# A q/k buffer for each half, 128-row bias terms, and the projections taken out of PSUM one head later

### What is the reference?

```python
def attention(encoded, decoded):               # encoded = ctx, decoded = layernorm(x)
    q = decoded @ Wq.T + bq
    k = encoded @ Wk.T + bk
    v = encoded @ Wv.T + bv                    # each split into 16 heads of 16
    attn = softmax(q @ k^T)                    # per head, not scaled
    z = attn @ v                               # heads put together again
    return layernorm(z + decoded) * gamma + beta

def ffn(x):                                    # x = layernorm of the residual stream
    logits = x @ gate_weight.T                 # 8 experts
    gates = logits * (logits >= kth_smallest(logits, 4 * 256 * 6))
    h = gelu(x @ w1.T + b1); y = h @ w2.T + b2 # per expert
    return sum_over_experts(y * gates)

x = x + attention(ctx, layernorm(x))
x = x + ffn(layernorm(x))
```

### What does the change do?

`qk_hi` and `qk_lo` become one buffer for each half, and the ScalarE copy of a half waits for the stacking DMAs of the same half one batch earlier. The bias terms of the projections are matmuls over 128 rows, zero but for the first ones, where they were over 8 rows (q, k) and 2 rows (v). On ScalarE and VectorE the copies of the projections come one slot later, on TensorE the second projection one slot and the transposes of `xhat2` two slots later; the rows of the norms on ScalarE come one slot later. `gamma` and `beta` are kept once and read with a broadcast, and `xhat2` and `lgT` lie in the tile `zT`, with waits for it.

```diff
     gate_lo = sb("gate_lo", [P, KC, P], F32R)
-    gamma = sb("gamma", [P, TB, D])
-    beta = sb("beta", [P, TB, D])
+    gamma, beta = (sb(n, [P, 1, D]) for n in ("gamma", "beta"))
     b_qk = sb("b_qk", [P, 2, KC])
     b_parts = sb("b_parts", [P, 2, 2, KC], F32R)
-    qk_bias = sb("qk_bias", [4 * KC, P], F32R)
-    v_bias = sb("v_bias", [2, D], F32R)
-    pick = sb("pick", [4 * KC, 2 * KC], F32R)
-    one = sb("one", [2, 1], F32R)
+    qk_bias = sb("qk_bias", [P, P], F32R)
+    v_bias = sb("v_bias", [P, D], F32R)
+    pick = sb("pick", [P, 2 * KC], F32R)
+    one = sb("one", [P, 1], F32R)
     tiny = sb("tiny", [P, 1])
...
-    qk_hi, qk_lo = (sb(n, [P, 2, S], F32R) for n in ("qk_hi", "qk_lo"))
+    qk_hi, qk_lo = ([sb(f"{n}{h}", [P, 2, S], F32R) for h in range(2)] for n in ("qk_hi", "qk_lo"))
     qk_stk = [sb(f"qk_stk{h}", [P, UH, 2, S], F32R) for h in range(2)]
...
     u = sb("u", [P, TB, D])
-    xhat2 = sb("xhat2", [P, TB, D])
-    lgT = sb("lgT", [P, S])
+    xhat2 = zT
+    lgT = zT[:, 0, :]
...
         for name, dst in (("gamma", gamma), ("beta", beta)):
-            sp.dma_start(dst[:], io[name]).then_inc(b_loaded, 16)
+            sp.dma_start(dst[:], io[name][:, 0:1, :]).then_inc(b_loaded, 16)
         sp.wait_ge(const_set, 1)
...
             wait(sp, s_full, head(n - 1, h, UH))
-            sp.dma_start(qk_stk[h][0:DH, :, :, :].bitcast(F32), qk_hi[:].bitcast(F32)).then_inc(stacked[h], 16)
+            sp.dma_start(qk_stk[h][0:DH, :, :, :].bitcast(F32), qk_hi[h][:].bitcast(F32)).then_inc(stacked[h], 16)
             for row, i, src in ((1, 0, qk_hi), (1, 1, qk_lo), (2, 0, qk_lo), (2, 1, qk_hi)):
                 sp.dma_start(qk_stk[h][row * DH:(row + 1) * DH, :, i, :].bitcast(F32),
-                             src[:, i, :].bitcast(F32)).then_inc(stacked[h], 16)
+                             src[h][:, i, :].bitcast(F32)).then_inc(stacked[h], 16)
...
         pool.memset(gate_raw, 0.0).then_inc(gate_set, 1)
+        pool.memset(qk_bias[:].bitcast(F32), 0.0)
+        pool.memset(v_bias[:].bitcast(F32), 0.0).then_inc(bias_zero, 1)
         for h in range(2):
...
                 alone(pool, pool_passed)
-                pool.tensor_tensor(u[:], u[:], gamma[:], ALU.mult)
-                pool.tensor_tensor(tiles, tiles, beta[:], ALU.add).then_inc(xb_ready, 1)
+                pool.tensor_tensor(u[:], u[:], gamma[:].to_broadcast([P, TB, D]), ALU.mult)
+                pool.tensor_tensor(tiles, tiles, beta[:].to_broadcast([P, TB, D]), ALU.add).then_inc(xb_ready, 1)
                 wait(pool, xb_ready, p2 + 1)
...
             wait(act, qk_full, 2 * n + h + 1)
-            wait(act, stacked[1 - h], 16 * STACK_DMAS * (n + h))
-            act.activation(qk_hi[:], turn, ACT.Copy).then_inc(qk_hi_ready, 1)
+            wait(act, stacked[h], 16 * STACK_DMAS * n)
+            act.activation(qk_hi[h][:], turn, ACT.Copy).then_inc(qk_hi_ready, 1)
...
             wait(act, z_full, 2 * b + h)
+            wait(act, lg_full, b - 2)
+            wait(act, x2T_full, b + h - 2)
             act.activation(zT[:], pv, ACT.Identity, bias=tiny[:, 0:1]).then_inc(zT_ready, 1)
...
                         copy_z(p, 1)
-                    if at == (1, 0) and live(1):
+                    if at == (1, 1) and live(1):
                         keep_v(n)
...
                         residual(p)
-                    if at == (0, 5) and live(1):
+                    if at == (0, 6) and live(1):
                         qk_high(n, 0)
...
                         wait(act, lg_full, p3)
-                        act.activation(lgT[:], back[:, 0, :], ACT.Copy).then_inc(lgT_ready, 1)
+                        wait(act, z_full, cap(2 * b, 2 * B))
+                        act.activation(lgT, back[:, 0, :], ACT.Copy).then_inc(lgT_ready, 1)
                     if at == (1, 2) and live(0):
                         copy_z(b, 0)
-                    if at == (1, 3) and live(1):
+                    if at == (1, 4) and live(1):
                         qk_high(n, 1)
-                    if at == (1, 4) and live(-2):
+                    if at == (1, 5) and live(-2):
                         wait(act, in_root_done, ROOT_STEPS * (b - FIRST + 1))
                         wait(act, x2T_full, p2)
+                        wait(act, z_full, cap(2 * b + 1, 2 * B))
+                        wait(act, lg_full, b - 2)
                         alone(act, act_passed)
                         normalise(xhat2, lambda i: tile_of(x1, p2, i), FFN_IN, xhat2_ready)
-                    if at == (1, 6) and live(-1):
+                    if at == (1, 7) and live(-1):
                         wait(act, after_root_done, ROOT_STEPS * b)
...
                         normalise(u, lambda i: t[:, i, :], AFTER, u_ready)
-                    if at == (1, 5) and live(2):
+                    if at == (1, 6) and live(2):
                         wait(act, in_root_done, ROOT_STEPS * (b - FIRST + 1))
...
         split = {side: b_parts[:, side, :, :] for side in (0, 1)}
-        v_hi, v_lo, v_low = u[0:2, 1, :], xhat2[0:2, 0, :], xhat2[0:2, 1, :]
+        u2 = xres
+        v_hi, v_lo, v_low = u[0:2, 1, :], u2[0:2, 0, :], u2[0:2, 1, :]
         dve.tensor_copy(split[0], b_qk[:])
         dve.tensor_copy(v_hi.bitcast(F32R), u[0:2, 0, :])
-        dve.tensor_tensor(pick[:], ident[0:4 * KC, 0:2 * KC], ident[0:4 * KC, 2 * KC:4 * KC], ALU.add).then_inc(bias_split, 1)
+        dve.tensor_tensor(pick[:], ident[:, 0:2 * KC], ident[:, 2 * KC:4 * KC], ALU.add).then_inc(bias_split, 1)
         dve.wait_ge(tiny_set, 1)
...
         dve.wait_ge(bias_split, 3)
-        dve.scalar_tensor_tensor(v_bias[:], v_hi, ident[0:2, 0:1], v_low, ALU.mult, ALU.add)
+        dve.wait_ge(bias_zero, 1)
+        dve.scalar_tensor_tensor(v_bias[0:2, :], v_hi, ident[0:2, 0:1], v_low, ALU.mult, ALU.add)
         dve.wait_ge(bias_turned, 1)
-        dve.tensor_copy(qk_bias[:], back[0:4 * KC, 0, 0:P]).then_inc(bias_set, 1)
+        dve.tensor_copy(qk_bias[0:4 * KC, :], back[0:4 * KC, 0, 0:P]).then_inc(bias_set, 1)
         dve.wait_ge(const_set, 1)
...
             wait(dve, qk_hi_ready, 2 * n + h + 1)
-            dve.tensor_tensor(qk_lo[:], turn, qk_hi[:].bitcast(F32), ALU.subtract).then_inc(qk_lo_ready, 1)
+            dve.tensor_tensor(qk_lo[h][:], turn, qk_hi[h][:].bitcast(F32), ALU.subtract).then_inc(qk_lo_ready, 1)
...
                         norm_z(p, 1)
-                    if (h, j) == (0, 5) and live(1):
+                    if (h, j) == (0, 6) and live(1):
                         qk_low(n, 0)
...
                         statistics(AFTER, lambda i: t[:, i, :], after_stat_done)
-                    if (h, j) == (1, 3) and live(1):
+                    if (h, j) == (1, 4) and live(1):
                         qk_low(n, 1)
...
             three(turn[:, 0, :], [((w_hi["q"][:, c, half], w_lo["q"][:, c, half]), (xT_hi[:, c, :], xT_lo[:, c, :])) for c in range(KC)],
-                  [(qk_bias[:], pick[:, h:h + 1].to_broadcast([4 * KC, S]))])
+                  [(qk_bias[:], pick[:, h:h + 1].to_broadcast([P, S]))])
             three(turn[:, 1, :], [((w_hi["k"][:, c, half], w_lo["k"][:, c, half]), (ctx_hi[:, c, :], ctx_lo[:, c, :])) for c in range(KC)],
-                  [(qk_bias[:], pick[:, KC + h:KC + h + 1].to_broadcast([4 * KC, S]))]).then_inc(qk_full, 1)
+                  [(qk_bias[:], pick[:, KC + h:KC + h + 1].to_broadcast([P, S]))]).then_inc(qk_full, 1)
...
                 last = three(turn[:, i, :], [((ctx_hi[:, c, tok], ctx_lo[:, c, tok]), (w_hi["v"][:, c, :], w_lo["v"][:, c, :])) for c in range(KC)],
-                             [(one[:].to_broadcast([2, P]), v_bias[:])])
+                             [(one[:].to_broadcast([P, P]), v_bias[:])])
             last.then_inc(v_full, 1)
...
                         values(n)
-                    if (h, j) == (1, 1) and live(1):
+                    if (h, j) == (1, 2) and live(1):
                         wait(pe, v_raw_ready, n + 1)
...
                         attend(b, 0, 1)
-                    if (h, j) == (1, 5) and live(-2):
+                    if (h, j) == (1, 7) and live(-2):
                         wait(pe, xhat2_ready, p2 + 1)
```

More of the change, by code:

```diff
@@ L135, in attention @@
     z_stored = [sem(f"z_stored{h}") for h in range(2)]
-    bias_split, b_parts_set, bias_turned, bias_set, tiny_set = (sem(n) for n in (
-        "bias_split", "b_parts_set", "bias_turned", "bias_set", "tiny_set"))
+    bias_zero, bias_split, b_parts_set, bias_turned, bias_set, tiny_set = (sem(n) for n in (
+        "bias_zero", "bias_split", "b_parts_set", "bias_turned", "bias_set", "tiny_set"))
     gate_set, const_set, in_root_done, after_root_done, xb_ready, x1_ready, v_pos_done, v_ready, ctx_hi_done, ctx_ready = (sem(n) for n in (
```

### What does the profiler show before the change?

One profiled execution on the slowest core, in us unless ns is written; L12 is line 12 of the kernel. 1 busy time (PEld: TensorE's weight loads), 2 busy tenths in 40 slices (PEclk: granted clock), 3 DMA queues, 4 the chain that ended last, 5 costly groups with the idle time before them and its releaser, 6 DMA issues.

```text
span 2000.3 us, 37132 instructions
## 1 busy us (share of the span) xinstructions
PE 1897.0 (95%) x12939; PEld 1662.9 (83%) x12939; DVE 1152.6 (58%) x2280; ACT 688.5 (34%) x1301; POOL 390.3 (20%) x681
## 2 busy tenths in 40 slices
PE   4999999998499999999999999999999999999998
PEld 3776777776288989999999999999999999999997
DVE  4888888888377564444444444454444444444444
ACT  2667766766322222222222222222222222222222
POOL 4354555554300031100110110011011001100000
PEclk9999999999599999999999999999999999999999
DMA  4665656664100110010000001000100100000000
GB/s 86 87 93 85 92 87 98 81 92 62 54 2 0 42 44 1 0 43 1 0 21 22 1 0 42 1 0 0 43 1 0 42 1 0 0 1 12 21 21 32
DMA packets 75833, 65.53 MB, mean 33 GB/s; under 512 B 38138, under 2 KB 66916, under 8 KB 73700
## 3 DMA queue, kind: packets, MB, share of 16 engines
q1 hardware_dynamic: 75748, 64.40, 17.9%
HBM read 30.72 MB, written 8.39 MB: 20 GB/s over the span
## 4 chain that ended last, share of the span: by engine, by line
PE 71%; DVE 1%; ACT 0%; issue 0%; DVEq 0%; ACTq 0%
PE psum L1028 35%; PE psum L1015 35%; DVE stage L971 0%; DVE h_lo L919 0%; ACT h_raw L851 0%; PE psum L1055 0%; DVE h_hi L917 0%; PE psum L1075 0%; DVE x L927 0%; DVE w_lo L891 0%; ACT w_hi L843 0%; PE psum L1065 0%; DVE bit L965 0%; DVE x L993 0%; DVE tried L967 0%
## 5 line engine op out<-in xcount | busy, mean ns | idle before, releaser
L851 ACT ACTIVATE h_raw<-psum,b 128x512 f32<-128x512 f32 x512 | 351.9, 687 | 1085.9 <-PE psum L1015 1085.9
L917 DVE CAST h_hi<-h_raw 128x512 fp32r<-128x512 f32 x512 | 223.1, 436 | 692.1 <-ACT h_raw L851 689.0
L1028 PE MATMUL psum<-w_hi,h_hi 128*128 128x256 f32 x2048 | 575.8, 281 | 1.8 <-DVE h_lo L919 1.8
L1028 PE MATMUL psum<-w_hi,h_lo 128*128 128x256 f32 x2048 | 575.0, 281 | 0.0
L1028 PE MATMUL psum<-w_lo,h_hi 128*128 128x256 f32 x2048 | 574.5, 281 | 0.0
L1015 PE MATMUL psum<-x2T_hi,w_hi 128*128 (+1 forms) x1024 | 409.4, 400 | 4.9 <-DVE w_lo L891 4.9
L1028 PEld LDWEIGHTS psum<-w_lo,h_hi 128*128 128x128 f32 x2048 | 390.7, 191 | 19.0
L1028 PEld LDWEIGHTS psum<-w_hi,h_hi 128*128 128x128 f32 x2048 | 384.5, 188 | 26.1 <-DVE h_lo L919 3.9
L1015 PE MATMUL psum<-x2T_lo,w_hi 128*128 (+1 forms) x1024 | 405.1, 396 | 0.0
L1015 PE MATMUL psum<-x2T_hi,w_lo 128*128 (+1 forms) x1024 | 399.0, 390 | 0.0
L1028 PEld LDWEIGHTS psum<-w_hi,h_lo 128*128 128x128 f32 x2048 | 384.4, 188 | 0.0
(11 more groups left out here) (154 smaller groups left out, 1494.4 us busy)
## 6 DMA issues: line engine op xcount, KB each, us to landing
qk_stk<-qk_hi SPq DMA_DIRECT2D x32, 256.0 KB, 4.6
qk_stk<-qk_hi SPq DMA_DIRECT2D x64, 128.0 KB, 5.7
qk_stk<-qk_lo SPq DMA_DIRECT2D x64, 128.0 KB, 6.1
stage<-in_w1T SPq DMA_DIRECT2D x8, 1024.0 KB, 5.0
stage<-in_w2T SPq DMA_DIRECT2D x8, 1024.0 KB, 7.1
x<-in_x SPq DMA_DIRECT2D x16, 256.0 KB, 2.7
ctx_raw<-in_ctxT SPq DMA_DIRECT2D x16, 256.0 KB, 3.5
z_rows<-z SPq DMA_DIRECT2D x32, 128.0 KB, 3.5
```

Source lines behind the costliest of these rows:

```text
L851: act.activation(h_raw[j % 2][:], h_bank[j % HB], ACT.Gelu_apprx_tanh, bias=b1_now[s][:, j:j + 1]).then_inc(gelu_done, 1)
L917: dve.tensor_copy(h_hi[j % HN][:], h_raw[j % 2][:]).then_inc(h_hi_done, 1)
L1028: last = pe.matmul(y_bank[y][:, c, :], a[j % HN][:, tok], m[s][:, j, :], start=(j == 0 and i == 0 and c % 2 == 0), stop=(j == JC - 1 and i ...
```

### How fast was the old version?

| | before |
|---|---|
| median of 3 runs | 2005.74 us |
| profiled execution: its time, its span | 2002.05 us, 2000.3 us |
| busy over the span: TensorE, weight load, VectorE, ScalarE, GpSimd | 95%, 83%, 58%, 34%, 20% |
| 300 to 400 us (attention): TensorE, VectorE, ScalarE, GpSimd busy in 100 us | 91.92, 87.66, 70.75, 53.69 us |
| 1000 to 2001 us (experts): TensorE, VectorE, ScalarE busy in 1001 us | 994.43, 470.61, 244.42 us |
| granted TensorE clock, 300 to 400 us and 1000 to 2001 us | 1.00, 1.00 |
| 200 to 432 us: batches in the stretch (16 halves projected) | 8 |

### What was expected?

TensorE was taken to bound the attention stage (26.6 of 29.0 us a batch), VectorE close behind (25.4). The terms -26 - 20 + 23 = -23 us, with a few more from ScalarE's freer order, gave 1979 us, range 1960 to 2001.

### What happened to the run time?

Run time went down by 1.6%.

The changed kernel takes 1973.92 us in the median of five runs (1973.01 to 1974.54), against 2005.74 us before, in five runs too (2001.56 to 2008.73). The ratio is 0.9842, with a 95% interval of 0.9829 to 0.9856: 1.6% faster, or 31.8 us by the medians.

A forecast was written before the change was run, and what follows sets the result against it.

The forecast's parts named there:

- 26 us gained from the bias terms: TensorE, attention stage: each 8-row bias term costs 0.27 us, six a batch, 16 batches, all on the path: 26 us.
- 20 us from the second buffer: Attention stage: two q/k buffers end ScalarE's 2.55 us wait for stacking transfers and TensorE's 1.2 us a batch: 20 us.
- 23 us lost at the batches' ends: Batch's end: TensorE idles 0.62 + 0.84 = 1.46 us while ScalarE copies the second norm's transposes before the next exponential: 23 us.
- ScalarE's freer order: ScalarE, attention stage: later copies end its waits for the projections, and its freer order gives a few us more.
- The broadcast gamma and beta and the shared tiles: Attention stage: the broadcast gamma and beta and the shared tiles were claimed to lie off the path; no size given.
- The strongest way to the other side: Repeated operand breaks rhythm, bias terms gain nothing; batch-end stall holds up VectorE, costing 2 us a batch: 2018 us; slower 0.08.
- Batches of about 27.3 us: Attention stage: batches were to take about 27.3 us instead of 29.0, still over VectorE's 25.4 us.

### Why was the prediction right, and where its terms were not?

The forecast was 1979 us (1960 to 2001), and 1973.9 us was measured. Its sum was 26 us gained from the bias terms, 20 us from the second buffer, 23 us lost at the batches' ends, and a few us gained from ScalarE's freer order.

The main cause of the gain is that the bias terms no longer break TensorE's rhythm, and the second q/k buffer is what lets that reach the time. With the bias terms put back to 8 and 2 rows and all else as changed, the kernel took 2006.5 us, so these few rows carry all of the 31.8 us. With the single buffer put back and all else as changed it took 2007.7 us, so the buffer does too. The two are not a sum. With the engines' order of work, the slots, left as before (each ratio is to the kernel before timed beside that kernel, at 2004.4 us for the lower row and 2008.2 us for 1999.2 us):

| time, ratio to before | one q/k buffer | two q/k buffers |
|---|---|---|
| 8-row and 2-row bias terms | 2005.7 us, 1 | 1999.2 us, 0.9958 (0.9940 to 0.9977) |
| 128-row bias terms | 2018.0 us, 1.0061 (1.0040 to 1.0082) | 1966.3 us, 0.9804 (0.9783 to 0.9824) |

Alone, the 128 rows cost 0.6% and the buffer gives 0.4%; together they give 2.0%. The later slots then take 7.6 us back, to 1973.9 us.

- *The bias terms break the rhythm for 0.27 us each, six a batch, all on the path: 26 us.* The mechanism is right, the size was too small. The break was read over two steps between matmuls, and the third step is long too: three steps took 0.74 us before and take 0.35 us after, so 0.39 us at a term with more of the projection behind it. On average it is 0.34 us (2.03 us a batch between the changed kernel with few and with 128 rows, for six terms). In the trace with few rows the weight loads of the term and of the matmul behind it start together with their matmuls, where they otherwise start 0.11 us ahead. It is worth 32.6 us with two buffers in the new slots and 32.9 us in the old ones. "All on the path" fails without the second buffer: there the 128 rows made the kernel 0.6% slower.
- *The second buffer gives 20 us, TensorE's wait of 1.2 us a batch.* This is the step that failed, because a wait was priced as if it stayed the same under the other part of the change. With one buffer, ScalarE's copy of the second half's queries and keys ends a chain of nearly fixed length: the queue stores z, reloads it, and only then stacks the first half out of the buffer, 12.6 to 13.1 us from the store to the copy, before the change and with the 128-row terms alone. While TensorE's work in between takes about as long, the chain costs little, and the buffer alone gave about 8 us, nearly none of it in the loop (29.2 us a batch against 29.3). When TensorE gets faster, the chain takes the gain (2.59 us of idle time in one piece where it was 0.40) and more, since the granted clock falls behind the longer wait (0.95 on average from 200 to 424 us). Estimated from TensorE's busy time, the single buffer then costs 1.9 us of idle time and 1.7 us of slower work a batch in the old slots, and 1.4 and 0.8 us in the new ones, where the forecast had 1.2 us. With the 128-row terms in place the buffer is worth 2018.0 - 1966.3 = 51.7 us in the old slots and 2007.7 - 1973.9 = 33.8 us in the new ones.
- *The transposes in the last head make TensorE stand 1.46 us at each batch's end: 23 us lost.* The stall is there, 1.69 us a batch, once in each of the 8 batches from 200 to 424 us. Its price was too high: moved one slot earlier the transposes give 7.9 us back, as 1.02 us of waiting stay.
- *The broadcast gamma and beta and the shared tiles lie off the path.* In the changed kernel, from 200 to 424 us, ScalarE waits for nothing when it writes the second norm's rows. In the old slots it waits 0.70 us a batch there, and what that costs was not run.
- *ScalarE's freer order gives a few us more.* ScalarE's waits for the q/k projections do shrink (23.6 us in 8 batches with the old slots, 4.9 us as changed), but all slot moves together cost 7.6 us, so whatever they give is less than their stall. In the traces they cost 11.9 us up to the twelfth of the sixteen batches' copies of the second norm (425.6 us against 413.7 us with the old slots) and give 5.9 us of it back up to the last copy (504.8 against 498.9 us); why the end is shorter was not tried.
- *The strongest way to the other side* had the break come from the repeated operand. The 8-row and the 128-row term repeat it alike, and only the first breaks the rhythm (0.73 against 0.35 us over three steps). It also priced the stall at the batch's end at 2 us; moving the transposes one slot earlier gave back 0.7 us a batch.
- *Batches of about 27.3 us.* They took 28.0 us. The forecast spread its gain over 16 like batches, 1.7 us each. The steady ones gained 1.3 us each, and of 28.6 us in the trace 16.3 lie before and behind the nine that were measured.

The direction was earned, by the bias terms; that the total came out near was in part luck, because the terms' errors went opposite ways. Taken in the order buffer, bias terms, slots, the buffer gave 7 to 9 us (against 2005.7 or 2008.2 us) where 20 were forecast, the bias terms 33 where 26 were, and the slots cost 8 where about 20 net were: 32 to 34 us by these runs, against 27 forecast and 31.8 measured. In the other order the bias terms come out at a loss of 14 us and the buffer at a gain of 52.

### What carries over to other kernels?

A chain of transfers of fixed length that just fits behind an engine's work costs little in the trace, but it is the next bound: before that work is made shorter, free the buffer that the chain holds, or the gain turns into idle time and, behind it, a lower clock. A matmul over a few rows among 128-row ones cost far more here than its own record showed; read the starts of its neighbours, on both sides and two steps behind, and fill it up with zero rows where the memory is there. In a fixed order of work, do not put TensorE's part in the last slot before an engine's copy that stands ahead of the exponential which TensorE needs next.

### What was not expected of the hardware?

- A matmul over 8 or 2 rows among 128-row ones cost 0.34 us more than a 128-row one, on average over four of 8 and two of 2 rows a batch. That is almost three steps of 0.12 us, though its record is only 0.1 us longer (0.37 against 0.27 us). Its weight load, and the one behind it, no longer start 0.11 us ahead of their matmuls but together with them.
- A saving of work on TensorE made the kernel slower by 0.6%, because idle time grew into one piece of 2.59 us and another of 1.05 us close behind, and the granted clock in the next 4 us was 0.63. From 200 to 424 us TensorE was busy for 26.2 us a batch, where the same matmuls took 24.5 us at a clock of 1.00. The waits of at most 1.7 us in the changed kernel left it at 1.00.
